# Two graph layers with a dense adjacency: the bias term on ScalarE and GpSimd, the last rows' low part on GpSimd, 69 native chunks of layer one in place of 86, and three at the head of layer two

## The chip, the cores and the metric

The kernel runs on one core of one Trainium2 chip. The metric is the device time of one execution in microseconds (us). Before the change the median of 3 runs is 2274.81 us (2274.49 to 2275.22).

## What is computed

Two layers share one dense 10000 x 10000 adjacency matrix in fp32. Cut to what matters:

```python
h  = relu(layernorm(x))                                   # x: 10000 x 128
x  = x + relu(adj @ (item_feat @ W_item.T + b_item) + h @ W_user.T + b_user)
h2 = relu(layernorm(x))
d  = rowsum(adj) ** -0.5                                  # 0 where the sum is 0
x  = x + ((d[:, None] * adj * d[None, :]) @ h2) @ W.T + b
```

In the kernel the first line of layer one becomes `(adj @ item_feat) @ W_item.T + rowsum(adj) * b_item + ...`, so the product of a row sum with `b_item`, plus `b_user`, is a term of its own: the bias term.

## The kernel before, in words

The adjacency is cut in chunks: 512 rows (block b, 20 of them, the last 272 wide) by 512 columns (chunk k, 20 of them, the last 272, of which 16 are left over behind two whole tiles of 128). A chunk of 1 MB is loaded once per layer by SP into one of five raw buffers. A *turn* is one block of rows; turns 0 to 19 are layer one, 20 to 39 layer two.

A chunk is multiplied in one of two ways. A **native** (whole) chunk goes to TensorE as fp32 (`L666`): four matmuls, eight instructions in the trace. A **split** chunk is cut in a high part by ScalarE (`L319`, a_hi) and a low part by VectorE (`L486`, a_lo = raw - a_hi), and TensorE makes three fast matmuls per tile (`L674`, `L676` with a_hi, `L683` with a_lo), twelve in all. There are two buffers of each part, so ScalarE begins the high part of a chunk only when TensorE has used the high part of the split chunk two before, and VectorE likewise with its low part. The features need both parts too: a *conversion* (ScalarE `L329`, then VectorE `L473`) makes them before the first split chunk that uses them.

In layer one every chunk is also summed over its columns for the row sums: three planes by VectorE (`L515`, acc), one by GpSimd (`L298`, acc_plane); at the end of a turn three adds fold them. So a split chunk costs VectorE a_lo and acc, a native one acc alone. In layer one the adjacency chunks k < min(b, 10) are also multiplied with layer two's features that are ready by then (part_ps): such a chunk, D in the orders, is split and has 24 matmuls. S is any other split chunk, N a native one.

The last chunk of a turn's columns (k = 19, the tail) has 16 rows left over; they are stacked three times in one tile. VectorE makes the low part of that stack (`L484`) and then a_lo of the two whole tiles; TensorE multiplies the stack last (`L688`).

The order of a turn's chunks is written out by hand in `ORDERS`, one string of N, S and D per turn (turns 11 to 18 share one). The rest of the work is hung on positions of the turn: row sums on TensorE at position 1 (`L696`), projection to nat at position 4 (`L704`, `L706`), bias and residual on VectorE at position 7 (`L577` to `L589`), the norms' statistics at 10 and their end at 12, ScalarE's norm outputs at 13 and 14. Every engine has the instructions in the order of the chunks.

Of the kernel before, what the change touches and what calls it, by code (L numbers as in the profile page):

```python
# [27 lines left out]
class Step:  # L28


    def __init__(self, p, b, pos, k, length):
# [760 lines left out]
```

## Time and profile before

| | |
|---|---|
| profiled execution, us | 2275.62 |
| its span, us | 2273.8 |
| TensorE busy (the matmul row) | 2251.2 us, 99% |
| VectorE busy | 2108.7 us, 93% |
| ScalarE busy | 1204.4 us, 53% |
| GpSimd busy | 435.1 us, 19% |
| native chunks | 86, all in layer one |

The page gives the busy time of each engine; the busy share is an average over layer one (up to about 1566 us) and layer two, which have different limits. In layer one VectorE is busy 93 to 98% of a stretch, in layer two 87 to 89%; GpSimd works in layer one alone. A matmul's recorded duration overlaps the next one, so its price is read from the distance of two starts.

### The profile page before, as it was taken

The numbers are of one execution on the slowest core, as the hardware profiler recorded it, in microseconds if no ns is written. First come the engines' busy times: TensorE is split into PE (matmuls) and PEld (weight loads), VectorE is DVE, ScalarE is ACT, GpSimd is POOL, SyncE is SP. The second block draws the span as 40 slices with busy tenths as digits, with TensorE's granted clock in tenths as the row PEclk, the third lists the DMA queues.
The fourth block names the chain that finished last, engine by engine and source line by source line (L and its number), as shares of the span: only waits on it lengthen the run. The fifth ranks groups of instructions, "written<-read, shape, count | busy, mean of one in ns | idle before, by whom it ended". The sixth has DMA issues, their size and how long they took to land.

```text
span 2273.8 us, 26252 instructions
## 1 busy us (share of the span) xinstructions
PE 2251.2 (99%) x9792; PEld 1752.9 (77%) x9792; DVE 2108.7 (93%) x1883; ACT 1204.4 (53%) x929; POOL 435.1 (19%) x348
## 2 busy tenths in 40 slices
PE   8999999999999999999999999999999999999999
PEld 5566667777777788788788788788788887888887
DVE  7999999999999999999999999998888888888888
ACT  3344443444454454354354354456766676666665
POOL 2323332223222222222222222221000000000000
PEclk9999999999999999999999999999999999999999
DMA  9888877777777677777677677668999999999998
GB/s 383 349 318 315 317 302 285 301 289 274 282 263 263 250 269 256 262 266 252 260 268 252 257 271 253 254 219 328 379 400 394 403 397 401 401 408 411 415 409 301
DMA packets 118206, 714.91 MB, mean 314 GB/s; under 512 B 13120, under 2 KB 14144, under 8 KB 38208
## 3 DMA queue, kind: packets, MB, share of 16 engines
q1 hardware_dynamic: 98928, 679.72, 78.7%
q10 hardware_dynamic: 19152, 33.53, 4.0%
q8 instruction: 77, 1.26, 0.2%
q14 instruction: 49, 0.40, 0.0%
HBM read 695.45 MB, written 17.74 MB: 314 GB/s over the span
## 4 chain that ended last, share of the span: by engine, by line
PE 92%; DVE 4%; DMA 2%; ACT 1%; issue 1%; SPq 0%; ACTq 0%; DVEq 0%
PE s_ps L683 20%; PE s_ps L674 20%; PE s_ps L676 20%; PE s_ps L666 12%; PE part_ps L676 6%; PE part_ps L674 6%; PE part_ps L683 6%; DVE a_lo L486 2%; ACT a_hi L319 1%; DVE acc L515 1%; DMA raw<-adj 1%; PE nat L726 1%; PE nat L706 1%; PE nat L704 1%; PE h_ps L696 1%
## 5 line engine op out<-in xcount | busy, mean ns | idle before, releaser
L319 ACT ACTIVATE a_hi<-raw 128x2048 fp32r<-128x2048 f32 (+1 forms) x569 | 1065.0, 1878 | 787.1 <-PE s_ps L676 335.3
L486 DVE TENSOR_TENSOR a_lo<-raw,a_hi 128x2048 fp32r<-128x2048 f32 (+2 forms) x569 | 1228.6, 2164 | 129.4 <-ACT a_hi L319 123.9
L674 PE MATMUL s_ps<-a_hi,feat 128*128 128x512 f32 (+1 forms) x2196 | 875.2, 400 | 8.0 <-ACT a_hi L319 6.6
L676 PE MATMUL s_ps<-a_hi,feat 128*128 128x512 f32 (+1 forms) x2196 | 843.5, 385 | 0.0
L298 POOL TENSOR_TENSOR acc_plane<-acc_plane,raw 128x512 f32<-128x512 f32 (+1 forms) x340 | 434.2, 1277 | 1129.7 <-DVE a_lo L486 1052.2
L515 DVE TENSOR_TENSOR acc<-acc,raw 128x1536 f32<-128x1536 f32 (+1 forms) x360 | 619.6, 1721 | 5.5 <-DVE acc L515 0.5
L683 PE MATMUL s_ps<-a_lo,feat 128*128 128x512 f32 (+1 forms) x2196 | 588.2, 388 | 8.7 <-DVE a_lo L486 8.0
L674 PEld LDWEIGHTS s_ps<-a_hi,feat 128*128 128x128 f32 x2196 | 413.4, 188 | 104.5 <-issue 19.9
L683 PEld LDWEIGHTS s_ps<-a_lo,feat 128*128 128x128 f32 x2196 | 401.7, 188 | 108.5 <-DVE a_lo L486 31.6
L676 PEld LDWEIGHTS s_ps<-a_hi,feat 128*128 128x128 f32 x2196 | 413.7, 188 | 92.7 <-issue 14.1
L666 PE MATMUL s_ps<-raw,feat_f 128*128 128x512 f32 (+1 forms) x688 | 304.1, 589 | 0.0
L666 PEld LDWEIGHTS s_ps<-raw,feat_f 128*128 128x128 f32 x688 | 129.7, 190 | 135.5 <-issue 128.1
L674 PE MATMUL part_ps<-a_hi,feat 128*128 128x512 f32 (+1 forms) x580 | 220.5, 382 | 0.0
L676 PE MATMUL part_ps<-a_hi,feat 128*128 128x512 f32 (+1 forms) x580 | 220.5, 382 | 0.0
L683 PE MATMUL part_ps<-a_lo,feat 128*128 128x512 f32 (+1 forms) x580 | 151.0, 382 | 0.0
L676 PEld LDWEIGHTS part_ps<-a_hi,feat 128*128 128x128 f32 x580 | 108.9, 188 | 21.1
L674 PEld LDWEIGHTS part_ps<-a_hi,feat 128*128 128x128 f32 x580 | 108.9, 188 | 21.1
L683 PEld LDWEIGHTS part_ps<-a_lo,feat 128*128 128x128 f32 x580 | 107.0, 188 | 21.0
L350 ACT ACTIVATE root<-rec 128x12 f32<-128x12 f32 (+2 forms) x21 | 4.4, 212 | 108.6 <-DVE rec L556 108.6
L379 ACT ACTIVATE s_t<-s_ps 128x512 f32<-128x512 f32 (+1 forms) x20 | 11.7, 584 | 61.1 <-PE part_ps L683 50.7
L329 ACT ACTIVATE feat<-feat_f 128x512 fp32r<-128x512 f32 x38 | 23.5, 618 | 25.3 <-DMA feat_f<-items 25.3
L359 ACT ACTIVATE feat_f<-x1d,shift,rs 128x128 f32<-128x128 f32 x43 | 17.8, 483 | 35.8 <-DVE shift L572 35.8
(67 smaller groups left out, 684.4 us busy)
## 6 DMA issues: line engine op xcount, KB each, us to landing
raw<-adj SPq DMA_DIRECT2D x624, 1024.0 KB, 6.8
raw<-adj_last SPq DMA_DIRECT2D x30, 544.0 KB, 4.6
x_and_d<-x1d ACTq DMA_DIRECT2D x20, 258.0 KB, 5.3
x_in<-x_and_d ACTq DMA_DIRECT2D x20, 258.0 KB, 10.2
feat_f<-items SPq DMA_DIRECT2D x20, 256.0 KB, 8.6
x_in<-xs ACTq DMA_DIRECT2D x20, 256.0 KB, 3.0
out<-res ACTq DMA_DIRECT2D x20, 256.0 KB, 7.9
part_of_second<-res ACTq DMA_DIRECT2D x18, 256.0 KB, 2.4
```

Of the source, the lines that this page charges most:

```text
L298: nc.gpsimd.tensor_tensor(plane, plane, raw[:, st.slot, 3 * n:4 * n], ALU.add).then_inc(plane_summed, 1)
L319: nc.scalar.activation(a_hi[:, st.s % SPLIT, 0:st.width], raw[:, st.slot, 0:st.width], ACT.Copy).then_inc(a_hi_ready, 1)
L329: nc.scalar.activation(feat[c.hi][:], feat_f32[c.lo][:], ACT.Copy).then_inc(feat_hi_ready, 1)
L486: nc.vector.tensor_tensor(a_lo[:, st.s % SPLIT, 0:width], raw[:, st.slot, 0:width], a_hi[:, st.s % SPLIT, 0:width].bitcast(f32), ALU.subtr ...
L515: nc.vector.tensor_tensor(here, here, planes_of(st), ALU.add).then_inc(summed, 1)
L666: last = nc.tensor.matmul(out_, feat_f32[lo][:, t], raw[:, st.slot, t * n:t * n + n], start=opens and t == 0, stop=closes and t == C - 1)
L674: nc.tensor.matmul(out_, feat[lo][:, t], high[:, t * n:t * n + n], start=opens and t == 0, stop=False)
L676: last = nc.tensor.matmul(out_, feat[hi][:, t], high[:, t * n:t * n + n], start=False, stop=False)
L683: last = nc.tensor.matmul(out_, feat[hi][:, t], low[:, t * n:t * n + n], start=False, stop=closes and not st.tail and t == C - 1)
L696: last = nc.tensor.matmul(sums_ps[:, c:c + 1], total[:, c * P:(c + 1) * P], ones[:], start=True, stop=True)
L704: nc.tensor.matmul(nat[:, c * F:(c + 1) * F], s_t[:, c * P:(c + 1) * P], wi_sb[:], start=True, stop=False)
L706: last = nc.tensor.matmul(nat[:, c * F:(c + 1) * F], h0_t[:, c * P:(c + 1) * P], wu_sb[:], start=False, stop=True)
```

## The change

Four things change.

1. `STAY_NATIVE` loses chunk 17 and `NATIVE_UNTIL` is altered: 69 native chunks in layer one in place of 86. Per turn: 9, 9, 9, 7, 7, 6, 5, 3, 2, 2, then 1 each; before 10, 10, 9, 8, 7, 6, 6, 4, 3, 3, then 2 each. The features of chunk 17 are now converted as well, and all orders are written anew.
2. Chunks 10, 11 and 12 of turn 20, the first of layer two, are native; their features are converted three positions later in turn 21.
3. The bias term: VectorE copies the row sums at position 3 in place of 7; ScalarE writes `b_item` times the row sum into tmp at position 5 (four instructions); GpSimd adds `b_user` (two instructions each at positions 5 and 6); VectorE at position 7 adds nat and tmp in one instruction in place of five.
4. In layer one the low part of the tail's 16 rows is made by GpSimd, behind VectorE's a_lo of the same chunk, and TensorE waits for it before its last matmul of the tail.

```diff
-STAY_NATIVE = (11, 17)
-NATIVE_UNTIL = {9: 10, 8: 8, 7: 7, 6: 7, 5: 5, 4: 4, 3: 3, 2: 2}
+WHOLE_H2 = (10, 11, 12)
+BIAS_AT = {5: (0, 1), 6: (2, 3)}
+STAY_NATIVE = (11,)
+NATIVE_UNTIL = {9: 10, 8: 8, 7: 7, 6: 7, 5: 6, 4: 5, 3: 3, 2: 3}
...
-        self.native = p == 1 and is_native(b, k)
+        self.native = is_native(b, k) if p == 1 else b == 0 and k in WHOLE_H2
...
-    "NSNSSSNSNSSNNNNSSNNS",
+    "NSNSSSNSNSNSNSNSSNNS",
...
-    "NDSSSDSDDSNDDDSSDSDD",
+    "NSDSSSSDDSDDDDSSDSDD",
...
+                if st.tail:
+                    low = (slice(STACK[2], STACK[2] + TAIL), st.s % SPLIT, slice(3 * n, 4 * n))
+                    pool.wait_ge(a_lo_ready, st.s + 1)
+                    if st.planes:
+                        pool.wait_ge(plane_summed, st.planes)
+                    if st.b:
+                        pool.wait_ge(bias_ready, C * st.b)
+                    nc.gpsimd.tensor_tensor(a_hi[low], raw[STACK[2]:STACK[2] + TAIL, st.slot, 3 * n:4 * n],
+                                            a_hi[low].bitcast(f32), ALU.subtract).then_inc(stack_ready, 1)
...
+            def add_biases(n, pos):
+                if pos not in BIAS_AT:
+                    return
+                pool.wait_ge(bias_scaled, n + 1)
...
+                for c in BIAS_AT[pos]:
+                    nc.gpsimd.tensor_tensor(tmp[:, c], tmp[:, c], bu_sb[:], ALU.add).then_inc(bias_ready, 1)
...
+                if pos == 5:
+                    act.wait_ge(sums_saved, n + 1)
+                    for c in range(C):
+                        last = nc.scalar.activation(tmp[:, c], bi_sb[:], ACT.Copy, scale=sums_sb[:, c:c + 1])
+                    last.then_inc(bias_scaled, 1)
...
+                if pos == 3:
+                    dve.wait_ge(row_sums_ready, n + 1)
+                    nc.vector.tensor_copy(sums_sb[:], sums_ps[:, 0:C]).then_inc(sums_saved, 1)
                 if pos == 7:
-                    dve.wait_ge(row_sums_ready, n + 1)
-                    link(nc.vector.tensor_copy(sums_sb[:], sums_ps[:, 0:C]))
                     dve.wait_ge(nat_ready, n + 1)
-                    for c in range(C):
-                        ins = nc.vector.scalar_tensor_tensor(tmp[:, c], bi_sb[:], sums_sb[:, c:c + 1],
-                                                             nat[:, c * F:(c + 1) * F], ALU.mult, ALU.add)
-                    ins.then_inc(nat_read, 1)
+                    dve.wait_ge(bias_ready, C * (n + 1))
+                    nc.vector.tensor_tensor(tmp[:].rearrange("p c f -> p (c f)"), nat[:],
+                                            tmp[:].rearrange("p c f -> p (c f)"), ALU.add).then_inc(nat_read, 1)
                     dve.wait_ge(nat_read, n + 1)
-                    link(nc.vector.tensor_tensor(tmp[:], tmp[:], bu_sb[:].unsqueeze(1).to_broadcast([P, C, F]),
-                                                 ALU.add))
...
+                    if st.p == 1:
+                        pe.wait_ge(stack_ready, st.b + 1)
                     for out_, lo, hi, opens, closes in made:
                         last = nc.tensor.matmul(out_, feat[hi][:, C - 1], high[:, 3 * n:4 * n], start=False, stop=closes)
```

The first place is VectorE in turn 0, from the last instruction of the norms' statistics (position 10) on; `newt`, `rs` and `shift` are the norms' end. Before:

```order
L556 RECIPROCAL rec<-val 128x4
L515 TENSOR_TENSOR acc<-acc,raw 128x1536 x2
L566 TENSOR_TENSOR newt<-root 128x4
L567 TENSOR_TENSOR newt<-newt,val 128x4
L568 TENSOR_SCALAR newt<-newt 128x4
L569 TENSOR_TENSOR rs<-root,newt 128x4
L572 TENSOR_TENSOR shift<-neg_mean,rs 128x4
L515 TENSOR_TENSOR acc<-acc,raw 128x1536
L473 TENSOR_TENSOR feat<-feat_f_16_65,feat 128x512
L515 TENSOR_TENSOR acc<-acc,raw 128x1536
L473 TENSOR_TENSOR feat<-feat_f_18_67,feat 128x512
L486 TENSOR_TENSOR a_lo<-raw,a_hi 128x2048
```

And in the changed kernel:

```order
L594 RECIPROCAL rec<-val 128x4
L524 TENSOR_TENSOR a_lo<-raw,a_hi 128x2048
L553 TENSOR_TENSOR acc<-acc,raw 128x1536
L511 TENSOR_TENSOR feat<-feat_f_16_65,feat 128x512
L553 TENSOR_TENSOR acc<-acc,raw 128x1536
L604 TENSOR_TENSOR newt<-root 128x4
L605 TENSOR_TENSOR newt<-newt,val 128x4
L606 TENSOR_SCALAR newt<-newt 128x4
L607 TENSOR_TENSOR rs<-root,newt 128x4
L610 TENSOR_TENSOR shift<-neg_mean,rs 128x4
L524 TENSOR_TENSOR a_lo<-raw,a_hi 128x2048
L553 TENSOR_TENSOR acc<-acc,raw 128x1536
```

Where the four native chunks stood together behind position 10, split and native chunks now alternate, so two a_lo stand within the same rows in which there was one at the end.

The second place is VectorE in a turn of 11 to 18, positions 5 to 7. Before:

```order
L486 TENSOR_TENSOR a_lo<-raw,a_hi 128x2048
L515 TENSOR_TENSOR acc<-acc,raw 128x1536
L577 COPY sums_sb<-h_ps 128x4
L580 SCALAR_TENSOR_TENSOR tmp<-bi_sb,sums_sb,nat 128x128 x4
L584 TENSOR_TENSOR tmp<-tmp,bu_sb 128x512
L589 SCALAR_TENSOR_TENSOR x1d<-tmp,x_in 128x512
L486 TENSOR_TENSOR a_lo<-raw,a_hi 128x2048
```

And in the changed kernel, from the copy at position 3 to position 7:

```order
L615 COPY sums_sb<-h_ps 128x4
L524 TENSOR_TENSOR a_lo<-raw,a_hi 128x2048
L553 TENSOR_TENSOR acc<-acc,raw 128x1536
L524 TENSOR_TENSOR a_lo<-raw,a_hi 128x2048
L553 TENSOR_TENSOR acc<-acc,raw 128x1536
L524 TENSOR_TENSOR a_lo<-raw,a_hi 128x2048
L553 TENSOR_TENSOR acc<-acc,raw 128x1536
L524 TENSOR_TENSOR a_lo<-raw,a_hi 128x2048
L553 TENSOR_TENSOR acc<-acc,raw 128x1536
L619 TENSOR_TENSOR tmp<-nat,tmp 128x512
L625 SCALAR_TENSOR_TENSOR x1d<-tmp,x_in 128x512
```

The copy stands four chunks earlier, and five instructions at position 7 are one.

The third place is TensorE in turn 20, chunks 9 to 13, in the changed kernel (before, all of them are split; feat_f_10, 12 and 13 are the buffers in which the features of chunks 10, 11 and 12 lie by then):

```order
L714 MATMUL s_ps<-a_hi,feat 128x512
L721 MATMUL s_ps<-a_lo,feat 128x512 x4
L704 MATMUL s_ps<-raw,feat_f_10_59 128x512 x4
L704 MATMUL s_ps<-raw,feat_f_12_61 128x512 x4
L704 MATMUL s_ps<-raw,feat_f_13_62 128x512 x4
L712 MATMUL s_ps<-a_hi,feat 128x512
L714 MATMUL s_ps<-a_hi,feat 128x512
```

Three native chunks stand in a row between the low part of chunk 9 and the high part of chunk 13.

## Rows read from the trace of the kernel before

**Rows 1.** Stretches: busy us (instructions) of PE, PEld, DVE, ACT, POOL, clock, DMA share, GB/s

```profile
600.00:700.00 100.00, 100.00 (x436) 78.18 (x435) 97.66 (x90) 47.53 (x39) 28.10 (x22) 1.00 0.74 270
1100.00:1200.00 100.00, 100.00 (x455) 80.99 (x454) 93.73 (x81) 47.22 (x38) 25.96 (x20) 1.00 0.72 262
1700.00:1800.00 100.00, 99.71 (x443) 81.28 (x442) 86.60 (x55) 68.75 (x36) 0.00 (x0) 1.00 1.00 398
```

**Rows 2.** The chain that ended last, 830 to 850 us: start, us, what

```profile
834.92 0.91 PE s_ps L683 x4
...
836.74 3.43 PE s_ps L666 x8
```

**Rows 3.** Groups of instructions by form: count | busy us, mean ns | idle before

```profile
L486 DVE TENSOR_TENSOR a_lo<-raw,a_hi 128x2048 fp32r<-128x2048 f32 x503 | 1147.3, 2287 | 123.4 <-ACT a_hi L319 120.8
L515 DVE TENSOR_TENSOR acc<-acc,raw 128x1536 f32<-128x1536 f32 x342 | 601.5, 1759 | 5.3 <-DVE acc L515 0.5
L298 POOL TENSOR_TENSOR acc_plane<-acc_plane,raw 128x512 f32<-128x512 f32 x323 | 421.1, 1304 | 1091.2 <-DVE a_lo L486 1014.0 <-DVE acc L515 50.8 <-DVE acc L512 26.3
L484 DVE TENSOR_TENSOR a_hi<-raw,a_hi 16x512 fp32r<-16x512 f32 x38 | 26.0, 683 | 5.5 <-ACT a_hi L319 4.5
L298 POOL TENSOR_TENSOR acc_plane<-acc_plane,raw 128x272 f32<-128x272 f32 x17 | 13.1, 770 | 38.6 <-DVE a_lo L486 38.1 <-DVE acc L515 0.4
L391 ACT ACTIVATE feat_f<-feat_f,x1d 128x128 f32<-128x128 f32 x42 | 13.3, 387 | 0.0
```

**Rows 4.** Timeline of VectorE, 866 to 875 us: start, us, what [idle before]

```profile
866.21 1.12 DVE L580 SCALAR_TENSOR_TENSOR tmp<-bi_sb,sums_sb,nat 128x128 f32<-128x128 f32 x4
867.37 0.69 DVE L584 TENSOR_TENSOR tmp<-tmp,bu_sb 128x512 f32<-128x512 f32 x1
868.09 0.69 DVE L589 SCALAR_TENSOR_TENSOR x1d<-tmp,x_in 128x512 f32<-128x512 f32 x1
868.70 2.28 DVE L486 TENSOR_TENSOR a_lo<-raw,a_hi 128x2048 fp32r<-128x2048 f32 x1
870.90 1.76 DVE L515 TENSOR_TENSOR acc<-acc,raw 128x1536 f32<-128x1536 f32 x1
872.57 2.28 DVE L486 TENSOR_TENSOR a_lo<-raw,a_hi 128x2048 fp32r<-128x2048 f32 x1
```

**Rows 5.** Timeline of turn 0, PE and DVE

```profile
45.04 1.20 PE L683 MATMUL s_ps<-a_lo,feat 128*128 128x512 f32 x4 [0.23 <-DVE a_lo L486]
48.91 1.20 PE L683 MATMUL s_ps<-a_lo,feat 128*128 128x512 f32 x4 [0.86 <-DVE a_lo L486]
49.94 13.89 PE L666 MATMUL s_ps<-raw,feat_f 128*128 128x512 f32 x32
50.44 0.86 DVE L536 BATCH_NORM_STATS2 stats<-x_in 128x6 f32<-128x128 f32 x4
52.77 3.62 DVE L515 TENSOR_TENSOR acc<-acc,raw 128x1536 f32<-128x1536 f32 x2
```

**Rows 6.** Timeline of PE, the head of turn 2

```profile
144.51 1.07 PE L683 MATMUL part_ps<-a_lo,feat 128*128 128x512 f32 x4
146.84 0.47 PE L674 MATMUL s_ps<-a_hi,feat 128*128 128x512 f32 x1 [1.26 <-ACT s_t L379]
```

**Rows 7.** Timelines of DVE and PE, 984 to 996 us: chunk 18 and the tail of turn 12

```profile
984.28 2.28 DVE L486 TENSOR_TENSOR a_lo<-raw,a_hi 128x2048 fp32r<-128x2048 f32 x1
987.47 1.07 PE L683 MATMUL s_ps<-a_lo,feat 128*128 128x512 f32 x4
992.84 1.23 DVE L486 TENSOR_TENSOR a_lo<-raw,a_hi 128x1024 fp32r<-128x1024 f32 x1
995.19 0.62 PE L683 MATMUL s_ps<-a_lo,feat 128*128 128x512 f32 x2
```

**Rows 8.** Timelines of POOL and DVE, 124 to 127 us

```profile
124.80 1.60 POOL L298 TENSOR_TENSOR acc_plane<-acc_plane,raw 128x512 f32<-128x512 f32 x1 [0.44 <-DVE acc L515]
124.57 0.68 DVE L473 TENSOR_TENSOR feat<-feat_f,feat 128x512 fp32r<-128x512 f32 x1
```

**Rows 9.** Turn 20: timeline of PE, and two stretches (columns as in Rows 1)

```profile
1595.69 1.20 PE L683 MATMUL s_ps<-a_lo,feat 128*128 128x512 f32 x4 [1.71 <-DVE a_lo L486]
1606.32 1.20 PE L683 MATMUL s_ps<-a_lo,feat 128*128 128x512 f32 x4 [2.01 <-DVE a_lo L486]
...
1590.00:1604.00 14.00, 12.29 (x54) 9.49 (x52) 13.72 (x31) 8.65 (x9) 0.00 (x0) 1.00 1.02 420
1608.00:1610.30 2.30, 2.30 (x7) 1.81 (x6) 2.20 (x6) 0.81 (x2) 0.00 (x0) 0.50 0.90 369
```

More of the change, by code:

```diff
@@ L131 @@
     if whole:
-        LAST_WHOLE[k] = whole[-1]
         place = max(first.g - 8, whole[-1].g + 2)
@@ L135 @@
         conversions.append(Conversion(1, k, place, first.g))
+        conversions[-1].whole = whole[-1]
     else:
@@ L138 @@
 for k in range(NB):
-    first = step_at(1, k + 1, k) if k < EARLY else step_at(2, 0, k)
+    first = step_at(1, k + 1, k) if k < EARLY else step_at(2, 1 if k in WHOLE_H2 else 0, k)
     conversions.append(Conversion(2, k, first.g - (4 if k < NB - 1 and k >= EARLY else 3), first.g))
+    if k in WHOLE_H2:
+        conversions[-1].whole = step_at(2, 0, k)
 conversions.sort(key=lambda c: (c.place, c.first_use, c.p))
@@ L245, in load_chunk @@
                         sp.wait_ge(summed, old.g + 1)
-                        if not old.tail and old.pos >= 2:
+                        if old.tail:
+                            sp.wait_ge(stack_ready, old.b + 1)
+                        elif old.pos >= 2:
                             sp.wait_ge(plane_summed, old.planes)
@@ L283, in sum_plane @@
             def sum_plane(st):
+                n = st.cols
+                if st.tail:
[7 more added lines that the diff above has]
+                                            a_hi[low].bitcast(f32), ALU.subtract).then_inc(stack_ready, 1)
                 if st.pos < 2 or st.tail:
                     return
-                n = st.cols
+                if st.pos and STEPS[st.g - 1].tail:
+                    pool.wait_ge(stack_ready, st.b + 1)
                 plane = acc_plane[:, 0:n]
@@ L302, in _ @@
                     sum_plane(st)
+                if 1 <= st.turn <= NB:
+                    add_biases(st.turn - 1, st.pos)
             pool.wait_ge(chunk_used, step_at(1, NB - 1, OLD_ITEM[NB - 1]).g + 1)
@@ L465, in convert @@
                 dve.wait_ge(feat_hi_ready, c.number + 1)
-                if c.p == 1 and c.k in LAST_WHOLE:
-                    dve.wait_ge(chunk_used, LAST_WHOLE[c.k].g + 1)
+                if c.whole:
+                    dve.wait_ge(chunk_used, c.whole.g + 1)
                 tiles = slice(0, C)
@@ L480, in split_chunk @@
                 width, n = st.tiles * st.cols, st.cols
-                if st.tail:
+                if st.tail and st.p == 2:
                     low = (slice(STACK[2], STACK[2] + TAIL), st.s % SPLIT, slice(3 * n, 4 * n))
```

34 lines of the change are left out of this document (21 added, 13 removed).

## The prediction

> **What bounds the kernel now.** I read the busy time by stretches first. TensorE is busy for all of a stretch of layer one, and VectorE for 93.7 to 97.7% of it; in layer two VectorE has more room, 86.6%, and the DMA engines none, a share of 1.00 [rows 1]. The reader is to see that two engines are nearly full in layer one and that a busy TensorE row alone doesn't say which of them sets the pace. The starts decide that. In the chain of waits a group of four matmuls on a low part takes 0.91 us, so a split chunk of twelve takes 2.73, and a native chunk 3.43 [rows 2]. From 150 to 1550 us the matmuls of the trace stand at these distances almost without a wait (busy 100.00 in both stretches of it) [rows 1]: TensorE sets the pace there, and what is taken off its own work comes off the time, as long as VectorE follows. VectorE pays 2.20 us for an a_lo and 1.67 for an acc, start to start [rows 4]: 3.87 for a split chunk against TensorE's 2.73 (S) or 5.46 (D), and 1.67 for a native one against 3.43. S chunks use up its lead, N and D give it back.
>
> **TensorE's own work.** 17 native chunks of layer one become split: 16 by 3.43 - 2.73 = 0.70, and one of turn 19, 272 wide, for which I take 0.3: **-11.5 us**. Three chunks of layer two become native: 3 x 0.70 = **+2.1**.
>
> **VectorE's work in a turn.** The bias ran 866.21 to 868.09 plus the residual; five instructions become one of the width of L584, so 1.16 (866.21 to 867.37) is saved and 0.72 stays [rows 4]. The tail's low part saves 0.68, about 0.70 with its gap [rows 3]. A turn that loses one native chunk pays an a_lo more: 2.20 - 1.16 - 0.70 = +0.34 on VectorE, while TensorE's turn is 0.70 shorter, so VectorE has 1.04 less room. In turns 2, 4 and 5, which keep their number, it has 1.86 more. Turns 10 to 18 had about 6% of 85 us idle on VectorE [rows 1], some of it handover between dependent instructions; room remains there. What matters inside the turn is the lead, a_lo's end to the first matmul that reads it. The tightest place of turn 12 is chunk 18: its a_lo starts at 984.28 and takes 2.28, TensorE reads it at 987.47, lead 0.91 [rows 7]. I walked the new order with the same durations and reach 0.4 to 0.7 there, and 1.4 to 2.0 in the new run of four S at positions 3 to 6, which begins with a lead over 4. So in turns 10 to 18 I expect no new wait: their nine native chunks come off whole.
>
> In 600 to 700 us (turn 8) 2.3 us of 100 are idle [rows 1]; 1.04 less room per turn for turns 7 and 8 leaves about nothing. In turn 9 the order puts S, S, S behind the norms' end (positions 13 to 15): 3 x (3.87 - 2.73) = 3.4 of lead, with about 1.1 for the norms' end, out of a lead that stands at 3 to 4. I take 1.6 for turn 8, 1.5 for turn 9 and 0.3 for turn 3: **+3.4**.
>
> **Turn 0.** TensorE already waited there for a_lo, 0.23 and 0.86, and then four native chunks (49.94, 13.89) covered the norms' statistics, 50.44 to 52.77 [rows 5]. The new order has S behind each N from there on, one a_lo and one conversion (chunk 17) more. In this turn VectorE gets none of the bias saving. Its work grows by 2.20 + 0.60, TensorE's shrinks by 0.70 (counted above): 3.5 us later against TensorE, less 0.2 for the tail at the end: **+3.3**, in three or four waits of 0.5 to 2 us. After a wait of 2.01 in turn 20 the granted clock stood at 0.50, that is 1.2 in place of 2.4 GHz, for 2.3 us [rows 9]; the same may happen here: **+0.7** as the middle of 0 and 1.4.
>
> **Turn 2's head** is now a native chunk, not the D chunk that needed part_ps freed by ScalarE. Low part at 144.51 plus 0.91 is 145.42, next start 146.84: the gap of 1.42 goes [rows 6]: **-1.4**.
>
> **GpSimd's new work.** The trace has no such instruction; the nearest are 1.304 us for 512 columns and 0.770 for 272 [rows 3]. The tail's low part is 512 columns on 16 partitions, so 1.3, with 0.16 to start. TensorE needs it two matmuls behind the low part. The tail's lead was 995.19 - (992.84 + 1.23) = 1.12 [rows 7]; with 0.70 saved in front and 0.46 for the two matmuls GpSimd has 2.28 us for 1.46: hidden, by 0.8. At twice the row (2.76) TensorE would wait 0.5 a turn, 9 us in all, the upper end; below zero it can't go, since no other work waits less for it. I take the row, hidden. A bias add of 128 columns is on the line through the two rows (2.2 ns a column) 0.45; four a turn, 1.8, hidden in GpSimd's idle time, and ready some 2.5 us after a_lo of position 6 while VectorE asks for it 3.3 to 5.5 us after. ScalarE's four copies are like L391's, 0.387 each [rows 3], 1.5 us at position 5, in front of the high part of position 6, where TensorE leaves it some 1.7.
>
> **One thing speaks against this move.** Beside a GpSimd add that began at 124.80 VectorE ran a conversion with both inputs in SBUF (124.57, 0.68), and the add took 1.60 in place of 1.30 [rows 3, 8]. The adds of before stood beside acc, which is in PSUM; the bias adds begin about 1.5 us behind an a_lo and so meet the next a_lo at 1.67. If each pair holds up a_lo by 0 to 0.9, a turn pays 0 to 1.8. I take the middle, 0.9, in the turns with no room (3, 7, 8, 9 at half): **+1.8**. The Trainium skill (SBUF — State Buffer, § SBUF: two separate sides) says that a VectorE instruction with two SBUF inputs and a GpSimd instruction that reads SBUF exclude each other for their whole length. The row agrees in that the add grew by 0.3; by that rule two adds let in ahead of each a_lo would cost the upper end, and the sum would be 2 us more.
>
> **Layer two's head.** From chunk 0 of turn 20 at 1566.3 to turn 21 at about 1631.4 are 65.1 us; the work is 19 x 2.73 + 1.6 for the tail + 2.8 for sums and nat = 56.3, so 8.8 to 9.1 are waits, two of them the a_lo waits of 1.71 and 2.01, and 1.3 the half clock behind the second [rows 9]. VectorE was busy 13.72 of 14.00 us there [rows 9], with bias, conversions and norms on top of a_lo. Now it loses the bias' 1.16, three a_lo (6.6) and three conversions (1.8) in just this turn. I expect under 2 us of waits left: **-7.2**. The three conversions fall in turn 21 at positions 5 to 7, beside the output's instructions; VectorE has 2.73 - 2.20 = 0.53 a chunk to make up 1.8 and waited a little for ScalarE there: **+0.5**.
>
> **Sum.** -11.5 + 2.1 + 3.4 + 3.3 + 0.7 - 1.4 + 1.8 - 7.2 + 0.5 = -8.3. The profiled execution took 2275.62, span 2273.8, so 2267.3 and a span of 2265.5. The median before is 0.8 lower than the profiled run, so 2266.5. Under 0.2% (4.5 us) either way can't be told from no change here.
>
> **The rivals.**
>
> *No new waits* (0.14). The buffers absorb turn 0's and turns 3 to 9's lateness. For it: TensorE had none in 150 to 1550 at a VectorE share of 97.7%. Against it: turn 0 did wait. Without 3.4, 1.8, 0.7 and 2 of 3.3: 2258.5.
>
> *Layer two's head is bound by the transfers* (0.09). The DMA share was 1.02 at 420 GB/s in 1590 to 1604 [rows 9], 4 chunks' data must come while TensorE would run faster, and a native chunk holds its raw buffer until TensorE is through. For it: ScalarE waited for raw in this turn. Then half to all of the 7.2 stays as waits for raw: with 5 of it, 2271.5.
>
> *The bias adds block VectorE everywhere* (0.11). 1.8 us a turn for turns 1 to 19: in turns 10 to 18 the lead of 1.4 behind position 6 is gone and 0.4 is waited, 3.6; in 1, 3, 7, 8 and 9 all of it, 9, of which 1.8 is counted: 2277. No change that can be told.
>
> *TensorE waits for the tail's low part* (0.04), the slower case. Place: the last matmul of the tail, 20 times. It decides when GpSimd starts over 1.67 us behind a_lo, since it then stands behind the next a_lo and ends 1.67 + 2.20 + 1.3 = 5.2 after; TensorE waits 5.2 - 2.3 = 2.9, or 55 us in 19 turns: 2321. Against it: GpSimd is 19% busy and its previous add ends long before. A quarter of the turns would already make it slower, 2280.
>
> **Chances.** The forecast, 0.62. Its own range: turn 0 +-1.5, turns 3 to 9 +-3, the head of layer two +-2.5: 2262 to 2271. Over 0.2% faster means under 2270.3: 0.60 of the forecast's share, all of the first rival, 0.04 of the second: 0.78. Within 0.2%: 0.17. Slower: 0.05. The range for 8 in 10 is 2260.5 to 2273.
>
> **What would show it.** The distance of native starts gone 17 times, steady turns 84.4 in place of 85.1 us; VectorE's share up in turns 7 to 9 and waits of TensorE for a_lo in turns 0, 8 and 9, and nearly none in turns 10 to 18; none over 1 us in turn 20 and full clock there; GpSimd at 22 to 23%; a_lo's mean still 2.29. Longer a_lo rows would show the blocked port, a row of TensorE waiting for GpSimd's a_hi the slower case; raw as the releaser in turn 20 the second rival. If turns 10 to 18 don't get shorter by 0.7 each, the main step is wrong.

## The result and the profile after

The changed kernel takes 2259.19 us (median of 4 runs, 2257.94 to 2260.55) against 2274.9 for the kernel before (2274.49 to 2275.22): a ratio of 0.993 with a 95% interval of 0.9919 to 0.9942, 15.7 us less. The prediction said 2266.5 with a range of 2260.5 to 2273: the sign was right, the gain was about twice the one forecast, and the time lies below the range. The profiled execution took 2258.52 with a span of 2256.7, against 2275.62 and 2273.8: 17.1 less.

The page's busy times, after:

```profile
PE 2239.2 (99%) x9848; PEld 1762.2 (78%) x9848; DVE 2102.3 (93%) x1798; ACT 1253.7 (56%) x1024; POOL 553.2 (25%) x448
```

VectorE's total hardly moved (2108.7 to 2102.3), GpSimd's grew by 118. Nothing in this line says where 17 us went; TensorE's busy time fell by only 12.0.

Stretches of the trace after, columns as in [rows 1]:

```profile
600.00:700.00 100.00, 99.84 (x449) 80.39 (x448) 98.89 (x82) 49.74 (x43) 40.45 (x31) 1.00 0.75 269
1100.00:1200.00 100.00, 100.00 (x457) 82.20 (x456) 96.51 (x80) 51.61 (x48) 39.59 (x30) 1.00 0.71 255
1700.00:1800.00 100.00, 99.88 (x447) 81.91 (x446) 86.95 (x51) 69.50 (x38) 0.00 (x0) 1.00 1.00 402
```

Against [rows 1] VectorE's busy time rose from 97.66 to 98.89 in turn 8 and from 93.73 to 96.51 in a steady turn, and TensorE still waits for 0.16 of 100 us and for none. The single wait of the first stretch is one for GpSimd's part of the tail (0.16, at 658.72). GpSimd is busy for 25% of the span where 22 to 23 was forecast; time in which one of its instructions waits inside its own row is counted as busy.

Groups by form, after: count | busy us, mean ns | idle before and its releasers.

```profile
L524 DVE TENSOR_TENSOR a_lo<-raw,a_hi 128x2048 fp32r<-128x2048 f32 x516 | 1182.5, 2296 | 118.6 <-ACT a_hi L352 116.3 <-DVE tmp L641 0.2
L329 POOL TENSOR_TENSOR tmp<-tmp,bu_sb 128x128 f32<-128x128 f32 x80 | 96.5, 1228 | 16.6 <-ACT tmp L424 16.6
L301 POOL TENSOR_TENSOR a_hi<-raw,a_hi 16x512 fp32r<-16x512 f32 x19 | 24.4, 1284 | 30.0 <-DVE a_lo L524 30.0
L424 ACT ACTIVATE tmp<-bi_sb,sums_sb 128x128 f32<-128x128 f32 x80 | 25.3, 387 | 7.2 <-DVE sums_sb L615 7.2
L619 DVE TENSOR_TENSOR tmp<-nat,tmp 128x512 f32<-128x512 f32 x20 | 13.6, 678 | 0.0
```

These answer to [rows 3] and [rows 4]. The tail's low part and ScalarE's copies cost what was forecast (1.28 and 0.387). The bias add on GpSimd shows 1.23 us on average in place of 0.45; what lies behind that average is told in the last section. And a_lo's mean rose from 2287 to 2296 ns.

Where the time went is read turn by turn. A turn is measured from the end of the last matmul on one block's chunks (that of the tail, or of the D chunk behind it) to that of the next, turn 0 from 5.37, where the first chunk can begin; all numbers are in us, from one trace each. e1 to e8 are the experiments below.

| turn | before | after | e1 | e2 | e3 | e4 | e6 | e8 |
|---|---|---|---|---|---|---|---|---|
| 0 | 73.62 | 74.43 | 74.22 | 75.16 | 75.01 | 73.48 | 74.43 | 74.94 |
| 1 | 66.59 | 65.64 | 65.64 | 65.64 | 66.29 | 66.86 | 66.31 | 65.64 |
| 2 | 69.90 | 68.38 | 68.38 | 70.30 | 68.63 | 69.90 | 70.34 | 68.38 |
| 3 | 70.36 | 69.88 | 69.84 | 70.37 | 69.75 | 70.36 | 70.53 | 69.66 |
| 6 | 77.11 | 76.38 | 76.36 | 76.90 | 76.73 | 77.11 | 77.60 | |
| 7 | 78.41 | 77.69 | 77.68 | 78.35 | 78.59 | 78.41 | 79.10 | |
| 8 | 80.40 | 80.15 | 80.18 | 81.07 | 80.53 | 80.40 | 81.93 | 79.84 |
| 9 | 83.09 | 82.37 | 82.40 | 82.94 | 82.99 | 83.09 | 83.79 | |
| 12 | 85.11 | 84.40 | 84.42 | 85.13 | 84.39 | 85.11 | 85.12 | 84.38 |
| 20 | 64.88 | 59.46 | 63.33 | 60.32 | 59.45 | 63.91 | 60.61 | 59.20 |
| 21 | 52.00 | 52.60 | 52.89 | 53.08 | 52.56 | 52.01 | 52.65 | 53.19 |
| 23 | 47.23 | 46.54 | 46.5 | 46.5 | 46.5 | 47.36 | 46.5 | 46.5 |
| 27 | 36.96 | 35.65 | 35.77 | 35.64 | 35.67 | 35.65 | 35.62 | 36.00 |

After less before: turns 0 to 3 give -2.1, turns 6 to 9 -2.4, turns 10 to 18 nine times -0.70 (-6.3), turn 20 -5.4, turn 21 +0.6, turns 23 and 27 -0.7 and -1.3, the others together +0.6: -17.

The first 28 us of turn 0, where TensorE waits for transfers and for ScalarE, differ between traces of one kernel by some 0.5. Behind them the turn repeats exactly. From the low part that begins near 28 us to the last matmul of turn 0's tail it is 78.60 - 28.31 = 50.29 us before and 79.41 - 27.93 = 51.48 after:

```profile
28.31 0.50 PE L683 MATMUL s_ps<-a_lo,feat 128*128 128x512 f32 x1 [0.15 <-DVE a_lo L486]
78.60 0.39 PE L688 MATMUL s_ps<-a_hi,feat 128*128 128x512 f32 x1
```

```profile
27.93 0.50 PE L721 MATMUL s_ps<-a_lo,feat 128*128 128x512 f32 x1 [0.16 <-DVE a_lo L524]
79.41 0.39 PE L728 MATMUL s_ps<-a_hi,feat 128*128 128x512 f32 x1
```

All four traces with turn 0's old order (before, e4, e5, e9) show 50.29 to 50.31 here, all eight with the new one 51.47 to 51.49.

### The profile page after: what moved, and what is told of

The parts are those of the page before. It is cut to its first block, busy times and chain, and to the rows that moved or that the text cites. A ratio compares the mean times of both kernels' runs of the same rounds, so it can differ in the third digit from the quotient of the medians.

```text
span 2256.7 us, 26528 instructions
## 1 busy us (share of the span) xinstructions
PE 2239.2 (99%) x9848; PEld 1762.2 (78%) x9848; DVE 2102.3 (93%) x1798; ACT 1253.7 (56%) x1024; POOL 553.2 (25%) x448
## 4 chain that ended last, share of the span: by engine, by line
PE 93%; DVE 3%; ACT 1%; DMA 1%; issue 1%; SPq 0%; ACTq 0%; DVEq 0%
PE s_ps L721 21%; PE s_ps L712 21%; PE s_ps L714 21%; PE s_ps L704 10%; PE part_ps L712 6%; PE part_ps L714 6%; PE part_ps L721 6%; DVE a_lo L524 2%; ACT a_hi L352 1%; DVE acc L553 1%; PE nat L746 1%; PE nat L744 1%; PE nat L766 1%; PE h_ps L736 1%; DMA feat_f<-items 1%
## 5 line engine op out<-in xcount | busy, mean ns | idle before, releaser
L352 ACT ACTIVATE a_hi<-raw 128x2048 fp32r<-128x2048 f32 (+1 forms) x583 | 1091.0, 1877 | 726.9 <-PE s_ps L714 343.5
L524 DVE TENSOR_TENSOR a_lo<-raw,a_hi 128x2048 fp32r<-128x2048 f32 (+3 forms) x583 | 1265.2, 2175 | 124.8 <-ACT a_hi L352 121.5
L712 PE MATMUL s_ps<-a_hi,feat 128*128 128x512 f32 (+1 forms) x2252 | 893.1, 398 | 5.6 <-ACT a_hi L352 5.5
L714 PE MATMUL s_ps<-a_hi,feat 128*128 128x512 f32 (+1 forms) x2252 | 864.2, 385 | 0.0
L721 PE MATMUL s_ps<-a_lo,feat 128*128 128x512 f32 (+1 forms) x2252 | 602.6, 388 | 5.6 <-DVE a_lo L524 4.7
L712 PEld LDWEIGHTS s_ps<-a_hi,feat 128*128 128x128 f32 x2252 | 423.6, 188 | 101.4 <-issue 17.4
L714 PEld LDWEIGHTS s_ps<-a_hi,feat 128*128 128x128 f32 x2252 | 423.8, 188 | 93.4 <-issue 13.1
L721 PEld LDWEIGHTS s_ps<-a_lo,feat 128*128 128x128 f32 x2252 | 411.9, 188 | 107.1 <-DVE a_lo L524 28.3
L704 PE MATMUL s_ps<-raw,feat_f 128*128 128x512 f32 (+1 forms) x576 | 256.2, 591 | 0.4 <-DMA raw<-adj 0.4
L704 PEld LDWEIGHTS s_ps<-raw,feat_f 128*128 128x128 f32 x576 | 108.8, 190 | 112.5 <-issue 107.4
L329 POOL TENSOR_TENSOR tmp<-tmp,bu_sb 128x128 f32<-128x128 f32 x80 | 96.5, 1228 | 16.6 <-ACT tmp L424 16.6
```

Source lines behind the costliest of these rows:

```text
L329: nc.gpsimd.tensor_tensor(tmp[:, c], tmp[:, c], bu_sb[:], ALU.add).then_inc(bias_ready, 1)
L352: nc.scalar.activation(a_hi[:, st.s % SPLIT, 0:st.width], raw[:, st.slot, 0:st.width], ACT.Copy).then_inc(a_hi_ready, 1)
L524: nc.vector.tensor_tensor(a_lo[:, st.s % SPLIT, 0:width], raw[:, st.slot, 0:width], a_hi[:, st.s % SPLIT, 0:width].bitcast(f32), ALU.subtr ...
L704: last = nc.tensor.matmul(out_, feat_f32[lo][:, t], raw[:, st.slot, t * n:t * n + n], start=opens and t == 0, stop=closes and t == C - 1)
L712: nc.tensor.matmul(out_, feat[lo][:, t], high[:, t * n:t * n + n], start=opens and t == 0, stop=False)
L714: last = nc.tensor.matmul(out_, feat[hi][:, t], high[:, t * n:t * n + n], start=False, stop=False)
```

## The experiments

There were ten runs, the last of them the changed kernel again. All edits are against the changed kernel.

**e1: the head of layer two split again.**

```diff
-WHOLE_H2 = (10, 11, 12)
+WHOLE_H2 = ()
```

> The changed kernel with no native chunk in layer two (chunks 10 to 12 of turn 20 split again, conversions back in turn 20); all else as changed. Theory L (waits come where VectorE's lead over TensorE, at one tight place, runs out): turn 20 has 3 x 0.70 less on TensorE, but VectorE gets back three a_lo and three conversions (8.4 us) in the stretch where it was full, so a_lo waits of 1.5 to 2 us return at chunks 11 to 13 and perhaps the half clock; turn 20 lasts 61.5 to 64.5 us (now 59.5), turn 21 is 0.5 shorter; the time is 1.5 to 4.5 us above the changed kernel. Rival B (the bias move alone cleared turn 20): no waits, turn 20 about 57.4, the time 2.6 below the changed kernel.

Measured: 2262.65 (2261.96 to 2263.88), ratio 0.9947 [0.9932, 0.9962], 3.5 above the changed kernel. Turn 20 is 63.33 against 59.46: the three native chunks cost TensorE 2.1 and took 6.0 of waits and slow clock away. In e1's timeline of TensorE (start, length, matmul, wait in brackets) they are there again:

```profile
1582.80 1.20 PE L721 MATMUL s_ps<-a_lo,feat 128*128 128x512 f32 x4 [0.36 <-DVE a_lo L524]
1593.43 1.19 PE L721 MATMUL s_ps<-a_lo,feat 128*128 128x512 f32 x4 [1.97 <-DVE a_lo L524]
1605.27 0.47 PE L712 MATMUL s_ps<-a_hi,feat 128*128 128x512 f32 x1 [0.72 <-ACT a_hi L352]
```

and behind the wait of 1.97 the granted clock, the third number from the end, is 0.50, the level of 1.2 GHz, where 1.00 is that of 2.4 GHz:

```profile
1595.00:1598.00 3.00, 3.00 (x8) 2.32 (x7) 2.83 (x9) 1.03 (x3) 0.00 (x0) 0.50 1.00 386
```

The changed kernel at that place, TensorE first and then ScalarE:

```profile
1585.40 1.07 PE L721 MATMUL s_ps<-a_lo,feat 128*128 128x512 f32 x4
1586.30 10.46 PE L704 MATMUL s_ps<-raw,feat_f 128*128 128x512 f32 x24
1596.20 0.79 PE L712 MATMUL s_ps<-a_hi,feat 128*128 128x512 f32 x1
```

```profile
1577.80 1.92 ACT L352 ACTIVATE a_hi<-raw 128x2048 fp32r<-128x2048 f32 x1 [1.17 <-DMA raw<-adj]
1592.08 1.91 ACT L352 ACTIVATE a_hi<-raw 128x2048 fp32r<-128x2048 f32 x1 [3.00 <-DMA raw<-adj]
```

The 24 instructions of three native chunks cover everything, and the half clock is gone: from 1583 to 1610 us the granted clock is 1.00. ScalarE waits 3.00 for raw, as the rival of the transfers said, but beside native chunks, where nobody waits for ScalarE. That the lighter bias alone would have cleared the turn is refuted: e1 has the lighter bias and still waits.

**e2: the bias term back on VectorE** (its five instructions at position 7, nothing on ScalarE and GpSimd), the new orders kept.

```diff
-                        last = nc.scalar.activation(tmp[:, c], bi_sb[:], ACT.Copy, scale=sums_sb[:, c:c + 1])
...
-                    nc.gpsimd.tensor_tensor(tmp[:, c], tmp[:, c], bu_sb[:], ALU.add).then_inc(bias_ready, 1)
...
+                    for c in range(C):
+                        ins = nc.vector.scalar_tensor_tensor(tmp[:, c], bi_sb[:], sums_sb[:, c:c + 1],
+                                                             nat[:, c * F:(c + 1) * F], ALU.mult, ALU.add)
+                    link(nc.vector.tensor_tensor(tmp[:], tmp[:], bu_sb[:].unsqueeze(1).to_broadcast([P, C, F]),
+                                                 ALU.add))
```

> The changed kernel with the bias term done by VectorE at position 7 as before (the copy of the sums stays at position 3); tail's low part stays on GpSimd, orders and native chunks as changed. VectorE pays 1.16 more a turn. Theory L: the lead at chunk 18 of turns 11 to 18 is 0.25 and it hangs on the norms' end, so 1.16 - 0.25 = 0.9 is waited in each of these eight turns, and 0.3 to 0.9 in turns 3, 5 to 9; turns 11 to 18 last 85.2 to 85.4 (now 84.4); in all +9 to +12. Theory S (only the sum of VectorE's work in a turn counts; 3 us of room are left in turns 10 to 18): turns 10 to 18 unchanged at 84.4, only turns 3, 7 and 8 longer, in all +2 to +3.

Measured: 2273.4 (2272.08 to 2274.72), ratio 0.9994 [0.9985, 1.0004]: no difference from before, 14.2 above the changed kernel, somewhat more than expected. Turn 12 takes 85.13 again, although it has one native chunk less than before. Its TensorE shows why:

```profile
985.58 1.07 PE L716 MATMUL s_ps<-a_lo,feat 128*128 128x512 f32 x4
988.79 1.20 PE L716 MATMUL s_ps<-a_lo,feat 128*128 128x512 f32 x4 [0.33 <-DVE a_lo L516]
```

The second low part begins 3.21 us behind the first, where a split chunk takes 2.73. What TensorE saves, it waits for a_lo. The bias on other engines is what makes the fewer native chunks worth anything.

**e3: the tail's low part back on VectorE**, with everything else of the change.

```diff
-                if st.tail and st.p == 2:
+                if st.tail:
```

(and GpSimd's instruction and the waits for it are gone)

> The changed kernel with the low part of the tail's 16 rows made by VectorE in both layers, as before; bias on ScalarE and GpSimd, orders and native chunks as changed. VectorE pays 0.70 more a turn, at position 17 or 18, behind the tight place. Theory L: the lead at the tail and at the D chunks behind it is 1.3 to 3.3 in turns 11 to 18, so nothing is waited there, turns stay 84.4; up to 0.5 in turns 0, 8 (lead 0.63) and at the head of layer two (lead 0.06): in all +0.5 to +2. Theory S agrees on turns 10 to 18. Rival G (a hidden wait of TensorE for GpSimd's part is in the changed kernel's turns): turns 11 to 18 get shorter by 0.1 or more.

Measured: 2262.58, ratio 0.9948 [0.9933, 0.9963], 3.4 above the changed kernel, more than expected. Turns 11 to 18 stay at 84.4; the rest is in turns 1, 7, 8 and 9 (0.65, 0.90, 0.38 and 0.62), where VectorE has no room, and in turns 2, 6 and 19 (0.25, 0.35 and 0.38). The 0.58 of turn 0 lies in its first 28 us, before the tail, and is none of it. So the 0.7 us that GpSimd takes off a turn is worth nothing in a steady turn and 0.4 to 0.9 in a full one.

**e4: the old orders and 86 native chunks**, the bias and the tail as in the change, layer two's head split.

```diff
-WHOLE_H2 = (10, 11, 12)
+WHOLE_H2 = ()
...
-STAY_NATIVE = (11,)
-NATIVE_UNTIL = {9: 10, 8: 8, 7: 7, 6: 7, 5: 6, 4: 5, 3: 3, 2: 3}
+STAY_NATIVE = (11, 17)
+NATIVE_UNTIL = {9: 10, 8: 8, 7: 7, 6: 7, 5: 5, 4: 4, 3: 3, 2: 2}
```

(and all strings of `ORDERS` as before)

> The changed kernel's bias and tail moves with the old orders, the old 86 native chunks of layer one and none in layer two. VectorE has 1.86 us less a turn, TensorE's work is that of the kernel before. Theory P (TensorE sets the pace in layer one): turns 3 to 19 as before within 0.1 each (85.1 in turns 10 to 18); the gain is turn 20's, where VectorE was full: 1.16 off the first a_lo wait and up to the half clock, -2 to -4; in all 2271 to 2273.5. Rival V (VectorE was the true bound): turns of layer one get shorter by up to 0.5 each, in all below 2268.

Measured: 2273.91 (2271.88 to 2274.68), ratio 0.9992 [0.9982, 1.0002]: no difference that can be told, and just above the range that was expected. In 1100 to 1200 us VectorE is at 92.25 in place of 93.73, and the turn is as long as before:

```profile
1100.00:1200.00 100.00, 100.00 (x454) 81.02 (x453) 92.25 (x77) 49.55 (x46) 34.52 (x27) 1.00 0.71 262
```

e2 and e4 together: moving the work without the orders gives nothing, the orders without the moved bias give nothing, the two together 15.7 (with 3.5 from layer two's head).

**e6: both parts back on VectorE** (the edits of e2 and e3 together), orders new.

> The changed kernel's orders, 69 native chunks and three in layer two, but bias and the tail's low part on VectorE as before. Theory L: the bias is waited for at chunk 18 (turns 11 to 18 at 85.1), the tail's 0.70 behind it is hidden there once more; so turns 11 to 18 stay at 85.1 to 85.2 and the rest adds 3 to 5 us in turns 0 to 9 and 19: 2276 to 2279, slower than the kernel before. Theory S (sums of a turn): 1.86 fits in the 3 us of room, turns 10 to 18 at 84.4, 2266 to 2269.

Measured: 2279.01 (2277.53 to 2280.1), ratio 1.0018 [1.0008, 1.0027], 4 us slower than before, as expected. Turns 7, 8 and 9 take 79.10, 81.93 and 83.79: longer than before (78.41, 80.40, 83.09) with less for TensorE to do. This is the balance in reverse: the new orders without the moved work cost more than they save.

**e8: layer one's bias without b_user**, so GpSimd's four bias adds a turn are left out and no other instruction moves.

```diff
-                pool.wait_ge(bias_scaled, n + 1)
-                for c in BIAS_AT[pos]:
-                    nc.gpsimd.tensor_tensor(tmp[:, c], tmp[:, c], bu_sb[:], ALU.add).then_inc(bias_ready, 1)
+                return
```

(VectorE waits at position 7, and GpSimd before the tail's low part, for ScalarE's part of the bias instead)

> The changed kernel without GpSimd's adds of b_user (layer one's bias term lacks b_user). It measures what these adds cost VectorE through the shared port. In the changed kernel an a_lo beside a GpSimd add took 2.35 and 2.56 us in place of 2.28, so 0.35 a turn. Theory L: a_lo's mean falls from 2296 to 2287 ns, no GpSimd row over 1.4 us is left beside an a_lo but those beside conversions; the lead at chunk 18 of turns 11 to 18 rises from 0.25 to 0.4 to 0.6, and since nothing waited there the turns stay 84.4; -0.3 to -1.5 in all, from turns 0 to 9. Rival X (the adds hold VectorE up by 0.9 a turn or more, as my prediction took it): the lead rises by 0.9, and 2 us or more go.

Measured: 2257.81 (2256.78 to 2258.17), ratio 0.9924 [0.9909, 0.9939]. The adds cost 1.4 us by the medians, which is about what the measurement can tell. The trace is sharper. a_lo's mean is back at 2287:

```profile
L519 DVE TENSOR_TENSOR a_lo<-raw,a_hi 128x2048 fp32r<-128x2048 f32 x516 | 1177.6, 2287 | 122.6 <-ACT a_hi L347 120.1 <-DVE tmp L636 0.2
```

and the smallest lead of turn 12 (a_lo's end to the matmul that reads it) is 980.71 - (977.82 + 2.28) = 0.61 without the adds

```profile
977.82 2.28 DVE L519 TENSOR_TENSOR a_lo<-raw,a_hi 128x2048 fp32r<-128x2048 f32 x1
980.71 1.07 PE L716 MATMUL s_ps<-a_lo,feat 128*128 128x512 f32 x4
```

and 980.83 - (978.30 + 2.28) = 0.25 with them, in the trace after:

```profile
978.30 2.28 DVE L524 TENSOR_TENSOR a_lo<-raw,a_hi 128x2048 fp32r<-128x2048 f32 x1
980.83 1.09 PE L721 MATMUL s_ps<-a_lo,feat 128*128 128x512 f32 x4
```

So the adds cost VectorE 0.36 us a turn, not the 0.9 of the prediction. Turns 3, 8 and 19 get 0.22, 0.31 and 0.34 shorter; steady turns do not.

**e5, e7, e9: turn 0 as before, and the conversions of turn 21 spread.** e5 gives turn 0 its old order and its tenth native chunk; e7 converts chunk 10 six chunks ahead of its first use in turn 21, and 11 and 12 two ahead; e9 has both.

```diff
-    return k in STAY_NATIVE or b < NATIVE_UNTIL.get(k, 0)
+    return k in STAY_NATIVE or b < NATIVE_UNTIL.get(k, 0) or (k == 17 and b == 0)
-    "NSNSSSNSNSNSNSNSSNNS",
+    "NSNSSSNSNSSNNNNSSNNS",
```

```diff
-    conversions.append(Conversion(2, k, first.g - (4 if k < NB - 1 and k >= EARLY else 3), first.g))
+    back = {10: 6, 11: 2, 12: 2}[k] if k in WHOLE_H2 else 4 if k < NB - 1 and k >= EARLY else 3
+    conversions.append(Conversion(2, k, first.g - back, first.g))
```

> The changed kernel with the old turn 0: ten native chunks there (17 too, its conversion at turn 1) and the old order; from turn 1 on as changed. In both kernels with the old turn 0 VectorE ran the first newt's TENSOR_SCALAR in 1.13 us and the first diff in 0.61, with the new one in 0.17 each. Theory O (these two hang on the order of turn 0, and give back 1.4 us of the 3.5 that the new order costs VectorE): the slow rows are there again, turn 0 lasts 73.5 (now 74.4), turn 1 up to 0.5 longer, the time 0.4 to 1 below the changed kernel. Rival W (they were an accident of two traces): both rows 0.17 and turn 0 at 72.2 to 72.8.

> The changed kernel with the conversions of chunks 10, 11 and 12 for layer two at positions 3, 8 and 9 of turn 21 in place of 5, 6 and 7. My term of +0.5 said that they are late beside the output's instructions at 5 and 6. If so: turn 21 lasts 52.0 to 52.2 (now 52.6, before 52.0). Rival: turn 21 varies by the transfers (without these conversions it took 52.9 in one trace): 52.4 to 53 again. The time changes by under 1 us either way.

> The old turn 0 of e5 and the spread conversions of e7 in one kernel. By the turns of the traces: turn 0 at 73.1 (1.4 less than the changed kernel), turn 21 at 52.1 (0.5 less), turn 20 up to 0.3 more: 1.4 to 1.9 below the changed kernel run beside it, about 2257.5. Rival: layer two varies by the transfers as much as this, no difference that can be told (under 0.7).

Measured: e5 2259.16 (ratio 0.9931 [0.9916, 0.9946]), e7 2257.88 (0.9927 [0.9912, 0.9941]), e9 2258.41 (0.9927 [0.9915, 0.994]). In the traces each does its part: turn 0 is 73.06 and 73.15 in e5 and e9 in place of 74.43, turn 21 is 52.11 in e7 and e9 in place of 52.60. In the times none can be told from the changed kernel; in e9's trace layer two gave some 1.8 back in later turns (26, 31 and 39), which I can't explain. Nor is turn 21 a matter of these conversions alone: e1, which makes them in turn 20, took 52.89 there. e9 was meant as the version that beats both kernels, and it isn't shown to be one.

**e10: the changed kernel once more**, beside e9.

> The changed kernel once more, beside e9 on the same chip, as its measure, and for a second trace of turns 0 to 9 and 20 to 27. All theories: 2257.9 to 2260.6; turns 0 to 19 as in the first trace within 0.2 us each; turn 23 at 46.5 and turn 27 at 35.7 if what layer two lost there against the trace before (0.7 and 1.3) was a wait of that one trace, and no work of the change.

Measured: 2258.85 (2258.4 to 2260.48), ratio 0.9932 [0.9918, 0.9945]; e9 is 0.44 lower. Its trace repeats the turns within 0.1 except turn 0 (74.93 in place of 74.43), turn 20 (59.17 in place of 59.46) and turn 25 (41.04 in place of 41.56). Half a microsecond of a whole turn 0, or of a turn of layer two in a single trace, is therefore not a finding; what turn 0 takes behind its first 28 us is one, since that repeats within 0.02.

## Why the prediction was right in sign and wrong in size

The time lies below the range because two steps of the prediction were too dear: the new a_lo waits of turns 3, 8 and 9 with the blocked port (5.2 forecast, 0.6 measured), and turn 0 (4.0 forecast, 1.5 to 1.9 measured). The rival "no new waits" gave 2258.5 (2258.6 by its own terms), and that is the time that came, within 0.7. Its reason was the right one for turns 3 to 9 and only half of it for turn 0; that it came so near is in part luck, since it left 1.3 for turn 0 and had nothing for the last row of this table. The terms, by the traces:

| term | forecast | measured | from |
|---|---|---|---|
| 17 chunks split | -11.5 | about -11.5 | turns 6, 7, 9 and 10 to 18 are 0.67 to 0.73 shorter each |
| three native at layer two's head | +2.1 | +2.1 | the length of L704's run in turn 20 |
| new waits, turns 3, 8, 9 | +3.4 | +0.6 with the next | turns 3 to 9, less 0.70 per chunk |
| blocked port, same turns | +1.8 | in the above | e8: 0.36 of lead a turn |
| turn 0 | +3.3, +0.7 | +1.5 (+1.9 behind the first 28 us, -0.4 in them) | 74.43 - 73.62 + 0.70; 51.48 - 50.29 + 0.70 |
| turn 2's head | -1.4 | -1.5 | turn 2 |
| turn 20's waits | -7.2 | -7.5 | 59.46 - 64.88 - 2.1 |
| conversions in turn 21 | +0.5 | +0.6 | turn 21 |
| not foreseen | 0 | -1.4 | turns 1, 19 and layer two behind 21 |

The measured terms add up to -17.1, as the spans do. Of the 8.8 us between forecast and trace, 4.6 are the waits of turns 3 to 9, 2.5 turn 0 (0.4 of it chance, in its first 28 us), 1.4 the last row and 0.3 turn 20.

**The main step held.** Steady turns were to take 84.4 in place of 85.1 and take 84.4, with no wait of TensorE. The tightest lead went from 0.91 [rows 7] to 0.25 in place of 0.4 to 0.7, at the same chunk, 18, the end of a run of S. GpSimd's tail part took 1.28 for the 1.3 forecast and was hidden: TensorE's matmuls waited 0.2 us for it in the whole execution; the slower rival did not happen. In turn 2 the native chunk follows the tail at once, where [rows 6] had 1.42 of gap:

```profile
145.04 0.39 PE L728 MATMUL s_ps<-a_hi,feat 128*128 128x512 f32 x1
145.27 1.02 PE L704 MATMUL s_ps<-raw,feat_f 128*128 128x512 f32 x2
```

**Turns 3 to 9 failed: 5.2 forecast, 0.6 measured.** Two terms were mis-sized. First, the lead in turn 9. The prediction took 3.4 + 1.1 "out of a lead that stands at 3 to 4" and added a wait of 1.5. In the trace after, the a_lo of the D chunk in front of the run, and the three of the run of S:

```profile
710.93 2.28 DVE L524 TENSOR_TENSOR a_lo<-raw,a_hi 128x2048 fp32r<-128x2048 f32 x1
716.23 2.29 DVE L524 TENSOR_TENSOR a_lo<-raw,a_hi 128x2048 fp32r<-128x2048 f32 x1 [0.25 <-ACT a_hi L352]
721.12 2.29 DVE L524 TENSOR_TENSOR a_lo<-raw,a_hi 128x2048 fp32r<-128x2048 f32 x1 [0.92 <-ACT a_hi L352]
725.00 2.28 DVE L524 TENSOR_TENSOR a_lo<-raw,a_hi 128x2048 fp32r<-128x2048 f32 x1
```

```profile
718.56 1.07 PE L721 MATMUL s_ps<-a_lo,feat 128*128 128x512 f32 x4
724.91 1.07 PE L721 MATMUL s_ps<-a_lo,feat 128*128 128x512 f32 x4
727.63 1.07 PE L721 MATMUL s_ps<-a_lo,feat 128*128 128x512 f32 x4
```

The matmul at 718.56 reads the a_lo of 710.93 (lead 5.35), that at 724.91 the one of 721.12 (lead 1.50) and that at 727.63 the one of 725.00 (lead 0.35). The run was entered with 5.35 and not with the 3 to 4 that I carried. It loses 5.0 where 4.5 was written, ends just above zero, and no wait follows. Every wait hangs on that entry lead, and a walk whose rounded distances are off by half a microsecond in a turn turns "just enough" into a wait. Turn 9 loses nothing where 1.5 was written, turn 3 loses 0.2 where 0.3 was. Turn 8 loses 0.45 where 1.6 was written, and not to the a_lo waits that were forecast: its one wait is for GpSimd's part of the tail:

```profile
657.94 0.61 PE L721 MATMUL s_ps<-a_lo,feat 128*128 128x512 f32 x2
658.72 0.50 PE L728 MATMUL s_ps<-a_hi,feat 128*128 128x512 f32 x1 [0.16 <-POOL a_hi L301]
```

These starts are 0.78 apart, where they are 0.46 in turn 0 (78.95 and 79.41), so 0.3 of the 0.45 are this wait. It is the step that the fourth rival named, at one of its twenty places; in e8 it is gone. Second, the port: 0.9 a turn was the middle of "0 to 0.9 for each of two pairs"; e8 gives 0.36 for the turn. The prediction knew both numbers as uncertain and wrote a wait each time, though TensorE's busy share of 100.00 in [rows 1] beside 97.66 of VectorE spoke for buffers that absorb such amounts.

**Turn 0 failed by half: 4.0 forecast, 1.9 measured behind its first 28 us.** The waits are where they were looked for:

```profile
52.08 1.20 PE L721 MATMUL s_ps<-a_lo,feat 128*128 128x512 f32 x4 [1.46 <-DVE a_lo L524]
59.09 1.20 PE L721 MATMUL s_ps<-a_lo,feat 128*128 128x512 f32 x4 [0.55 <-DVE a_lo L524]
65.82 1.20 PE L721 MATMUL s_ps<-a_lo,feat 128*128 128x512 f32 x4 [0.26 <-DVE a_lo L524]
69.69 1.20 PE L721 MATMUL s_ps<-a_lo,feat 128*128 128x512 f32 x4 [0.85 <-DVE a_lo L524]
```

They add up to 3.1. Before, the same stretch had the 1.1 of [rows 5] and one more:

```profile
68.87 1.20 PE L683 MATMUL s_ps<-a_lo,feat 128*128 128x512 f32 x4 [0.46 <-DVE a_lo L486]
```

So 1.6 are new; the stretch is 1.2 longer, 1.9 with the 0.70 of its native chunk. The half clock did not come: behind the wait of 1.46 the granted clock of 51 to 54 us is 1.00, while after 2.01 [rows 9] and 1.97 (e1) it fell. And two small VectorE instructions that were slow in the trace before are not slow in the new order. Before:

```profile
51.34 0.61 DVE L544 TENSOR_TENSOR diff<-stats 128x4 f32<-128x4 f32 x1
56.69 1.13 DVE L568 TENSOR_SCALAR newt<-newt 128x4 f32<-128x4 f32 x1
```

After:

```profile
48.76 0.17 DVE L582 TENSOR_TENSOR diff<-stats 128x4 f32<-128x4 f32 x1
56.26 0.17 DVE L606 TENSOR_SCALAR newt<-newt 128x4 f32<-128x4 f32 x1
```

That gives VectorE 1.4 us which the prediction, copying the old durations, did not have. The forecast of 4.0 less 0.7 for the clock and 1.4 for these two is the 1.9 that came.

**Turn 20 held in size, but for less of a reason than the text gives.** The prediction credited the bias, three a_lo and three conversions together. e1 shows that the native chunks carry 6.0 of the 7.5, and e4, which has the moved bias and tail but no native chunk there, gets turn 20 only from 64.88 to 63.91.

**Not foreseen.** Turn 27's 1.3 is a wait in the one trace of before (0.62 and 0.22 at 1927 to 1930); every other trace, e4's with the old orders too, has 35.6 to 36.0 there. So it belongs to that one execution and not to the old orders, and would account for most of what lies between 17.1 by the spans and 15.7 by the medians. In the other direction turn 25 of the trace after is 0.5 longer than that of all others. Turn 23's 0.7 goes with the new orders (all kernels that have them show 46.5 to 46.6, e4 47.4); why is open.

**The range** was too narrow below, since the waits of turns 3 to 9 and of turn 0 were counted as if each were near its middle, while their lower bound, none, was put in a rival of 0.14. They have one common cause, whether the leads hold, and so they vary together.

## What to carry to other kernels

With two engines nearly full, as here, work taken off the second one was worth nothing by itself (e4) and its room was worth all that the first one could then shed (e2, e6): price the pair, not the parts. Whether a turn gets a new wait is decided by the lead at its tightest chunk: carry the lead chunk by chunk from a row of the trace, with start distances not rounded, and where a walk ends within half a microsecond of zero, forecast "no wait" and "a wait" with their chances and not the middle. Terms that stand or fall by the same cause belong into one case of the range.
